# Mixture of experts, top-8 attention, mixture of experts: another order of work in attention, shared ScalarE function sets, and one program for all four stages

**Profile.** How to read it: one execution, slowest core, us unless ns; L and a number is a source line. 1 busy time by engine, 2 the same in 40 slices (tenths; PEclk the granted TensorE clock), 3 DMA queues, 4 the chain that set the end, 5 groups by cost and what they waited for, 6 DMA issues and landing times. The chain is left out here.

```text
span 2252.3 us, 33134 instructions; the slowest of 8 cores (2213.6 to 2252.3 us)
## 1 busy us (share of the span) xinstructions
PE 1765.7 (78%) x13850; PEld 1267.2 (56%) x13882; DVE 670.2 (30%) x1371; ACT 705.0 (31%) x1132; POOL 590.0 (26%) x510
## 2 busy tenths in 40 slices
PE   2129999899999999444556664189989899999997
PEld 1117776677767777222323332067867667776765
DVE  6252221222212222034554444412212122221222
ACT  8302232222322222054544564022322222232221
POOL 2022222222222311125332233133232223222321
PEclk9999999999999999767777777589999999999999
DMA  9837799997989980491332005959999999999941
GB/s 232 179 56 135 146 176 170 175 173 146 175 167 183 165 155 20 129 203 51 89 75 52 29 33 105 185 108 160 168 157 172 156 172 156 165 171 164 178 71 22
DMA packets 69957, 305.44 MB, mean 136 GB/s; under 512 B 30635, under 2 KB 30635, under 8 KB 57520
## 3 DMA queue, kind: packets, MB, share of 16 engines
q0 software_dynamic: 57712, 268.71, 67.5%
q1 hardware_dynamic: 12096, 34.61, 4.4%
HBM read 915.70 MB, written 67.11 MB: 436 GB/s over the span
## 5 line engine op out<-in xcount | busy, mean ns | idle before, releaser
L913 PE MATMUL ps<-arena 128*128 128x0 bf16 x4096 | 539.6, 275 | 49.6 <-DVE arena L1001 47.3
L920 PE MATMUL ps<-arena 128*128 128x0 bf16 x4096 | 537.5, 275 | 0.0
L948 PE MATMUL psc<-arena 128*128 128x0 bf16 x3072 | 529.6, 334 | 0.0
L1001 DVE TENSOR_TENSOR arena<-ps,arena 128x512 bf16<-128x512 f32 (+1 forms) x512 | 284.2, 557 | 718.9 <-PE ps L920 635.2
L913 PEld LDWEIGHTS ps<-arena 128*128 128x128 bf16 x4096 | 396.1, 99 | 109.5 <-DVE arena L1001 53.9
L920 PEld LDWEIGHTS ps<-arena 128*128 128x128 bf16 x4096 | 403.1, 99 | 51.0
L948 PEld LDWEIGHTS psc<-arena 128*128 128x128 bf16 x3072 | 258.0, 98 | 265.3 <-issue 0.3
L977 ACT ACTIVATE arena<-ps 128x512 bf16<-128x512 f32 (+1 forms) x512 | 249.1, 490 | 505.0 <-PE ps L913 465.7
L986 ACT ACTIVATE arena<-psc,cs 128x512 f32<-128x512 f32 x96 | 66.0, 687 | 544.7 <-PE psc L948 485.9
L227 POOL DMA_INDIRECT arena<-w,idx x128 | 127.1, 993 | 417.2 <-PE ps L920 292.1
L1008 DVE TENSOR_SCALAR arena<-psc,cs 128x512 f32<-128x512 f32 x96 | 72.0, 751 | 507.8 <-PE psc L948 449.8
(11 more groups left out here) (247 smaller groups left out, 1119.9 us busy)
## 6 DMA issues: line engine op xcount, KB each, us to landing
arena<-w POOLq DMA_DIRECT2D x12, 2048.0 KB
arena<-x SPq DMA_DIRECT2D x32, 512.0 KB, 11.0
arena<-yrows POOLq DMA_DIRECT2D x32, 512.0 KB, 7.5
xnrows<-arena SPq DMA_DIRECT2D x32, 256.0 KB, 9.4
y<-arena SPq DMA_DIRECT2D x16, 512.0 KB, 2.6
arena<-w,idx POOLq DMA_INDIRECT x192
arena<-xnrows,gidx POOLq DMA_INDIRECT x96
yrows<-arena,sidx POOLq DMA_INDIRECT x48
```

What stands on the lines that cost most here:

```text
L913: mm = t.matmul(pa[:, 0:cap].shape_from_register(shape(r, ab)), w[:, dc * 128:(dc + 1) * 128], x[:, dc * cap:(dc + 1) * cap].shape_from_re ...
L920: mm = t.matmul(pb[:, 0:cap].shape_from_register(shape(r, ab)), w[:, 1024 + dc * 128:1024 + (dc + 1) * 128], x[:, dc * cap:(dc + 1) * cap] ...
L948: mm = t.matmul(ps[4 + 2 * (y % 2) + half].shape_from_register(size), m.h[:, f * 512 + n * 128:f * 512 + (n + 1) * 128], m.w2[place2(r, f ...
L1001: v.tensor_tensor(m.h[:, c * 512:c * 512 + N], ps[2 * (n % 2) + 1][:, 0:N], m.sil[n % 3][:, 0:N], ALU.mult).then_inc(m.s_h, 1)
```

**Starting point.**

| | before |
|---|---|
| median of 3 runs | 2227.02 us (2224.95 to 2239.92) |
| profiled execution | 2253.99 us, span of its slowest core 2252.3 us |
| spans of the 8 cores | 2213.6 to 2252.3 us |
| mean granted TensorE clock, by die | 0.918 and 0.919 |
| busy TensorE, VectorE, ScalarE, GpSimd | 78%, 30%, 31%, 26% |
| expert stages: first and last work of TensorE (second stage) | last at 924.2 us (first stage), from 1469.3 us (second) |
| attention: first statistics of VectorE, routing begins | 969.3 us, 1401.1 us |

**Reference program.**

```python
x = x + 0.5 * ffn(layernorm(x))
x = x + attn(layernorm(x))
x = x + 0.5 * ffn(layernorm(x))

def ffn(x):                                  # 8 experts of 2048, the two best per token
    probs = softmax(x @ gate_w.T)
    weights, idx = top_k(probs, 2); weights /= weights.sum()
    return sum_k weights_k * ((silu(x @ w1[idx_k].T) * (x @ w3[idx_k].T)) @ w2[idx_k].T)

def attn(x):                                 # x is the normalized x
    sim = x @ x.T / sqrt(D), only s < t
    A = the 8 largest of each row of sim
    score = (x @ W_q.T) @ (x @ W_k.T).T / sqrt(32), -1e9 outside A
    msg = softmax(score) @ x
    blended = mix * x + (1 - mix) * msg
    return gelu(blended * gain + bias) * scale
```

**Change tried.** In attention the order of the parts inside a step is another on TensorE, ScalarE, VectorE and GpSimd, and the buffer ties follow it (similarities wait for the message of two turns before instead of three). ScalarE loads one function set that holds both Ln and Exp, by hand, and one for Gelu and one for Silu. The tiles of x for attention lie where no weights of the last expert row lie, so eight of them are read during that row; the ring of weight buffers is shifted by four places in the second expert stage for it. The first stage puts its normalized rows where routing has no buffer, and VectorE does not wait for their stores. The four stages are one block. Both w2 pieces of an expert stage's first row are read early, right behind the w13 pieces, and these early reads are split at 4096 elements.

The diff without its changes of indentation, cut:

```diff
+def place13(nth, r, k):
+    return (4 * nth + P13 * r + k) % RING13
...
-        self.xn1 = self.xnb[0:2] + [x.bitcast(BF16)[:, 0:D] for x in self.xt[0:14]]
+        self.xn1 = self.xnb[0:2] + [x.bitcast(BF16)[:, half * D:(half + 1) * D]
+                                    for x in self.xt[0:7] for half in range(2)]
-        self.q = vbf(32768, T)
...
-        self.x1 = [vf32((65536 if i < 8 else 155648) + 4096 * i, D) for i in range(NX1)]
+        self.x1 = [vf32((32768 if i < 8 else 155648) + 4096 * i, D) for i in range(NX1)]
+        self.q = vbf(65536, T)
...
+def early13(g, m, nth, k):
+    return g.dma_start(out=m.w13[place13(nth, 0, k)], in_=m.d_w13[k * 128:(k + 1) * 128, :],
+                       max_dma_last_dim=EARLY)
...
 def route_gpsimd(g, m, r, nth):
...
-    early2(g, m, 1).then_inc(m.s_w2[place2(0, 1)], 16)
...
 # first stage, GpSimd
-            early2(g, m, 0).then_inc(m.s_w2[place2(0, 0)], 16)
+        for k in range(P2):
+            early2(g, m, 0, k).then_inc(m.s_w2[place2(0, 0, k)], 16)
...
 # first stage, VectorE
             v.wait_ge(s_itop, NT)
-            for b in range(10, NT):
-                v.wait_ge(s_row[b], 16)
             v.wait_ge(s_const, 17)
             route_vector(v, m, r, 0)
...
 # first stage, ScalarE
+        a.preload_act_table_set(LN_EXP)
...
 # expert stage, GpSimd
+        if nth == 1:
+            for i in range(NX1):
+                g.wait_ge(m.s_out[i], 32 if i < 5 else 16)
...
 # expert stage, ScalarE
+        a.preload_act_table_set(SILU)
...
 # attention, SyncE
+        sync.wait_ge(m.s_p3, NF * (2 * NR - 2))
         for b in range(NX1):
+            if slot[b] < 8:
+                sync.dma_start(out=m.x1[slot[b]], in_=m.d_x[of(b), :]).then_inc(s_x[b], 16)
+        sync.wait_ge(m.s_yp, first_tile(2 * NR))
+        sync.wait_ge(m.s_put[2], 16 * (first_tile(2 * NR) // 3))
+        for b in range(NX1):
+            if slot[b] >= 8:
                 sync.dma_start(out=m.x1[slot[b]], in_=m.d_x[of(b), :]).then_inc(s_x[b], 16)
...
-            for i in range(NX1):
-                sync.wait_ge(s_out[i], 32 if i < 5 else 16)
...
 # attention, ScalarE
+            if s == 0 or 0 <= s - 7 < NT:
+                c.preload_act_table_set(LN_EXP)
...
+                c.preload_act_table_set(GELU)
                 c.activation(m.ge, m.tb, AF.Gelu).then_inc(s_gelu, 1)
...
 # attention, TensorE: messages (s-6)
-                    t.wait_ge(s_sime, sim0[min(a + 4, NT)])
+                t.wait_ge(s_sime, sim0[min(a + 3, NT)])
...
 # attention, TensorE: similarities (s-3)
-                        if a >= 4:
-                            t.wait_ge(s_tb, 2 * (a - 3))
+                    if a >= 3:
+                        t.wait_ge(s_tb, 2 * (a - 2))
...
 # build_program
-        first_stage(nc, es, m)
-        ffn(nc, es, m, 0)
-        attention(nc, es, m)
-        ffn(nc, es, m, 1)
+        stages = [first_stage(nc, es, m), ffn(nc, es, m, 0), attention(nc, es, m),
+                  ffn(nc, es, m, 1)]
+        with nc.Block() as block:
+            @block.sync
+            def _(sync):
+                stages[0]["sync"](sync)
+                stages[2]["sync"](sync)
...
```

More of the change, by code:

```diff
@@ L39 @@
 LEAST = 96
+EARLY = 4096
+LN_EXP = "natural_log_exp_and_others"
+SILU = "silu_and_others"
+GELU = "gelu_and_others"
 ORDER = list(range(1, NT)) + [0]
@@ L50, in first_tile, with place2, loads_before @@
     return 6 * (g // 2) + 2 * (g % 2)
[L53 to L59, removed]
+def place13(nth, r, k):
+    return (4 * nth + P13 * r + k) % RING13
+def place2(nth, r, k):
+    return (P2 * r + k) % RING2
+def loads_before(place, per, nth, r, k):
+    at = place(nth, r, k)
+    return sum(3 if rr == 0 else 2 for n in range(nth + 1) for rr in range(r if n == nth else NR)
+               for kk in range(per) if place(n, rr, kk) == at)
 def loaded13(nth, r, ab, k):
-    return 16 * (loads_before(RING13, P13, nth, r, k) + ab + (2 if r == 0 else 1))
+    return 16 * (loads_before(place13, P13, nth, r, k) + ab + (2 if r == 0 else 1))
 def loaded2(nth, r, ab, k):
-    return 16 * (loads_before(RING2, P2, nth, r, k) + ab + (2 if r == 0 else 1))
+    return 16 * (loads_before(place2, P2, nth, r, k) + ab + (2 if r == 0 else 1))
 def sems(nc, es, stage, names):
@@ new lines, in scalar_program @@
+    def scalar_program(a):
+        a.preload_act_table_set(LN_EXP)
+        a.wait_ge(s_lm, 16)
+        a.activation(m.scal[:, 5:6], m.scal[:, 0:1], AF.Exp, scale=-1.0).then_inc(s_sca, 1)
+        a.wait_ge(s_sc, 4)
+        a.activation(m.scal[:, 7:8], m.scal[:, 6:7], AF.Exp).then_inc(s_sca, 1)
+        a.wait_ge(s_sc, 6)
+        a.activation(m.scal[:, 7:8], m.scal[:, 7:8], AF.Ln).then_inc(s_sca, 1)
+        a.wait_ge(s_const, 8)
+        for t in range(NT + 2):
+            if t < NT:
+                a.wait_ge(s_mv, t + 1)
+                a.activation(m.rs[:, t:t + 1], m.mv[:, 2 * t + 1:2 * t + 2], AF.Ln,
+                             bias=m.eps).then_inc(s_ln, 1)
+                a.wait_ge(s_ln, t + 1)
+                a.activation(m.rs[:, t:t + 1], m.rs[:, t:t + 1], AF.Exp,
+                             scale=-0.5).then_inc(s_rs, 1)
+            if t >= 2:
+                b = t - 2
+                a.wait_ge(s_tr, b + 1)
+                if b >= 2:
+                    a.wait_ge(s_gate, b - 1)
+                a.activation(m.xnf[b % 2], m.psb[b % 2], AF.Copy).then_inc(s_tev, 1)
+        route_scalar(a, m, r)
@@ new lines, in gpsimd_program, with next13, next2, landed13 @@
+    def gpsimd_program(g):
+        def next13(r, k):
+            piece13(g, m, nth, r, 0, k).then_inc(m.s_w13[place13(nth, r, k)], 16)
+        def next2(r, k):
+            piece2(g, m, nth, r, 0, k).then_inc(m.s_w2[place2(nth, r, k)], 16)
+        def landed13(r, k):
+            g.wait_ge(m.s_w13[place13(nth, r, k)], loaded13(nth, r, 0, k))
+        def landed2(r, k):
+            g.wait_ge(m.s_w2[place2(nth, r, k)], loaded2(nth, r, 0, k))
+        def rows_of(r, ab, n):
+            slot = 2 * ab + n
+            gather(g, m, slot, tiles_of(r, ab)[n]).then_inc(m.s_xg[slot], 16)
+        def result(r, ab, n):
+            y0 = first_tile(first + 2 * r + ab)
+            y = y0 + n
+            if nth == 1 and r + ab > 0 and n == 0:
+                for z in range(y0 - tiles(ab + 1), y0):
+                    g.wait_ge(m.s_put[z % 3], 16 * (z // 3 + 1))
+            g.wait_ge(m.s_ya, y + 1)
+            g.wait_ge(m.s_yd, y + 1)
+            put(g, m, nth, y % 3, tiles_of(r, ab)[n]).then_inc(m.s_put[y % 3], 16)
+        def after(block, chunks):
+            g.wait_ge(m.s_p3, NF * block + chunks)
+        def again13(r, k):
+            piece13(g, m, nth, r, 1, k).then_inc(m.s_w13[place13(nth, r, k)], 16)
+        def again2(r, k):
+            piece2(g, m, nth, r, 1, k).then_inc(m.s_w2[place2(nth, r, k)], 16)
+        if nth == 1:
+            for i in range(NX1):
+                g.wait_ge(m.s_out[i], 32 if i < 5 else 16)
+        g.wait_ge(m.route[nth].ready2, 1)
+        for k in range(P2):
+            g.wait_ge(m.s_w2[place2(nth, 0, k)], loaded2(nth, 0, -1, k))
+            next2(0, k)
+        for n in range(4):
+            rows_of(0, 1, n)
+        for r in rows:
+            ga = first + 2 * r
+            gb = ga + 1
+            more = r + 1 < NR
+            if r > 0:
+                g.wait_ge(m.s_yp, first_tile(ga))
+                next2(r, 1)
+            if more:
+                after(ga, 2)
+                next13(r + 1, 0)
+                after(ga, 3)
+                rows_of(r + 1, 0, 0)
+            after(ga, 4)
+            again13(r, 0)
+            if more:
+                after(ga, 6)
+                rows_of(r + 1, 0, 1)
+            after(ga, 8)
+            again13(r, 1)
+            if more:
+                after(ga, 10)
+                landed2(r, 1)
+                next13(r + 1, 1)
+            after(ga, 12)
+            again13(r, 2)
+            after(ga, 16)
+            again13(r, 3)
+            result(r, 0, 0)
+            if more:
+                landed13(r + 1, 0)
+                next2(r + 1, 0)
+            result(r, 0, 1)
+            g.wait_ge(m.s_yp, first_tile(gb))
+            after(gb, 1)
+            again2(r, 0)
+            after(gb, 3)
+            again2(r, 1)
+            if more:
+                after(gb, 4)
+                landed13(r + 1, 1)
+                next13(r + 1, 2)
+                after(gb, 6)
+                rows_of(r + 1, 1, 0)
+                after(gb, 8)
+                landed2(r + 1, 0)
+                next13(r + 1, 3)
+                for n in range(1, 4):
+                    after(gb, 8 + 2 * n)
+                    rows_of(r + 1, 1, n)
+            for n in range(4):
+                result(r, 1, n)
+        for y in range(first_tile(first + 2 * NR) - 4, first_tile(first + 2 * NR)):
+            g.wait_ge(m.s_put[y % 3], 16 * (y // 3 + 1))
@@ new lines, in scalar_program, with keep @@
+    def scalar_program(a):
+        def keep(g, n):
```

(205 more changed lines are left out.)

1217 lines of the change are left out of this document (473 added, 744 removed).

**Predicted.** Expert stages stay bound by TensorE; attention is bound by no engine but by one serial chain per step. Savings of 115, 23, 27 and 18 us sum to 183, on 2227: 2044; predicted 2045 us, range 1990 to 2105.

**Outcome.** Run time went down by 7.6%.

The changed kernel takes 2063.39 us (median) against 2233.47 us for the kernel before: ratio 0.924, 95% interval 0.920 to 0.928. In each of these medians one of four executions ran in a slower state of the chip; it is left out of the ratio, and the other three of the kernel before have the median 2227.02 us from which the forecast starts. The profiled execution's slowest core spans 2061.4 us.

A forecast was written before the change was run, and what follows sets the result against it.

The forecast's parts named there:

- a serial chain: Attention, each step: message eviction to Exp, then the similarity evictions TensorE waits for, 39.0 of its 47.6 us.
- steps 7 to 14 and 15 to 18: Attention before the change: the first group 25.8 us per step, the second 30.2 us; estimated 17 early and 21 late.
- The order helps: Attention: similarities last, so one tile's maximum and mask run beside the next tile's messages; no size of its own.
- Two table loads per step instead of five: Attention: two loads of 1.28 us left per step; ScalarE then needs about 9 to 12 us.
- twelve steps: Attention: 8 x 8.8 + 4 x 9.2 = 107 us saved.
- the drain: End of attention: about 8 us saved, added to 107 us for 115 us.
- 23 us are saved: Behind the first expert stage: of 32.8 us without compute, some 10 left with eight tiles read early and no barrier.
- 27 us earlier: First stage: routing waits 33.2 us for stores of normalized rows; the gather still needs those, so 27 us taken.
- 18 us are saved: Ahead of the second expert stage: gather waits for stores, block end costs 15.9 us; 18 taken, weights sharing the queue.
- the four terms: Whole kernel: savings of 115 us in attention, 23 behind the first expert stage, 27 ahead of it, 18 ahead of the second.

**Why the prediction was right, and where its steps missed.**

The forecast was 2045 us (1990 to 2105), from 2227 us before; the changed kernel took 2063.39 us, a ratio of 0.924 (0.920 to 0.928). **The main cause is attention, which fell from 432 to 317 us, and in it the order of the parts of a step.** The new order with the old table loads takes 341.5 us, so it alone is worth 90 us; the shared function sets alone, on the old order, are worth 40 us (391.6 us); both together give 115 us. They overlap by 16 us, likely because both shorten the same chain.

- *No engine bounds attention; a serial chain through Gelu, residual, statistics, Ln, Exp and evictions does.* Right. Steps 7 to 13 fell from 26.3 to 16.9 us with the same work on TensorE, and on the slowest core of each kernel the similarities' wait from 47.6 to 0.5 us (in the mean of the 8 cores from 48.0 to 3.0 us). (The windows called steps 7 to 14 and 15 to 18 in the forecast hold, by the width of the tile, steps 6 to 13 and 14 to 17.)
- *The order helps since the similarities run beside the maximum and the mask.* At most a part of it: 35 of the 90 us are left for that. One swap on VectorE in the kernel before, the statistics of the new tile ahead of the residual of an old one, leaves similarities, maximum and mask where they were and takes 55 us off attention (377.5 us). In the old order ScalarE's Ln for the new tile, and behind it in its program the evictions that TensorE waited for, stood behind Gelu and the residual: evictions began 10.0 us behind Gelu's start, with the swap 5.3 us. So the larger part of the order's 90 us is this place of the statistics. The forecast named the chain but not this place, so that it had the size of attention's gain right is in part luck. How the other 35 us divide among messages, scores and similarities was not taken apart.
- *Two table loads per step instead of five make the steps 17 and 21 us long, 115 us in all.* Right in size: 16.9 and 21.4 us, 114.7 us. Inside it two misses cancel: the late steps had taken 28.6 us and not 30.2, so the eleven steps 7 to 17 gave 94 us where the forecast had 107 for twelve steps, and the drain behind them gave 14 us and not 8. 51 loads of 1.283 us are gone, 65 us of ScalarE, but they are worth 24 us in the new order and 40 us in the old one, so the others stood where nothing waited for ScalarE. The Trainium skill, page "ScalarE: Activation LUTs", section "Table sets: the hidden batching unit", says that Ln and Exp need one load with the set that holds both; the trace agrees, with 17 loads for Ln and Exp in the 27 steps.
- *Behind the first expert stage 23 us are saved by reading eight tiles of x early.* Right in size, 47.0 to 24.4 us; with all reads put back it is 39.4 us. Missed: on four of the cores, among them the slowest, the first expert stage is 10.7 us longer with the early reads, with one wait of 8 to 14 us in its last row, so that over these two stretches the reads leave about 4 of their 15 us there. As a whole the kernel took 2086.93 us with the reads put back, ratio 0.932 (0.924 to 0.939); in that run the later stretches, which the edit leaves alone, were 4 and 7 us longer, for a reason that is open.
- *The first expert stage starts 27 us earlier, as its token gather still waits for the stores of the normalized rows.* Too small: 36.6 us, from 160.5 to 123.9 us. The forecast let routing move and kept the stores as the limit. The stores no longer held it: GpSimd waited for the gather's indices and not for them. The limit that the runs show is GpSimd's queue: with ScalarE's table loads placed automatically again, routing began 25 us later and the expert stage at 125 us, within 1 us.
- *From the routing to the second expert stage 18 us are saved, by the block end that is gone and by earlier stores.* Wrong: 3.5 us. GpSimd's two waits there, 48.3 us for the stores and 15.9 us at the block's end, did go, but TensorE's own wait went from 40.7 us only to 35.2 us: it is now for the gathered tokens, which stand in GpSimd's queue behind six pieces of early weights, 2048 KB each. With the two w2 pieces of them issued behind the gathers the tokens came 22 us earlier, and the stage was longer by 25 us: the time was 2065 us. The failed step is to have taken waits that end last today as the cost, without asking what ends next: the same bytes had to come first in every version.

By luck, 14.5 us too much at the second expert stage's start and 9.6 us too little at the first one's nearly cancelled: the four terms, 183 us in the forecast, measured 177 us in the profiles. From the 2227 us that the forecast began with, the median moved by 164 us.

How the stores came early is seen in the DMA view. Issue to landing of the normalized rows in the stretch behind attention, before and after (KB each, us):

```profile
xnrows<-arena SPq DMA_DIRECT2D x3, 256.0 KB, 30.2
```

```profile
xnrows<-arena SPq DMA_DIRECT2D x4, 256.0 KB, 4.6
```

The change splits the early weight reads at 4096 elements. The Trainium skill, page "DMA: Bandwidth & Descriptors", section "Queues, rings and completion order", says that a DMA engine takes turns between its queues a packet at a time; the shorter landings of SyncE's stores beside GpSimd's weights agree with it, and GpSimd's own gathers, which stand in the queue of the weights, waited as shown above. No run changed the split alone, so that the split is what brought the stores forward is argued.

**What to carry to other kernels.**

Where every engine waits in turn, write down for each engine which old tile's work stands in its program ahead of what the next engine waits for; moving the statistics of a new tile ahead of the residual of an old one was worth 55 us here, more than the 40 us of 51 table loads removed in the same kernel. A removed wait is worth only what lies between it and the next one: before counting a start as earlier, add up the bytes that must have landed by then and see whose queue they stand in. Reads put into a stretch that "has room" should be checked on every core, as their place in the queue may cost on those cores that still need weights.

**What the runs showed of the hardware.**

**A VectorE instruction slowed by GpSimd.** The normalization of a tile (TENSOR_SCALAR, 128x1024, bf16 from fp32) took 0.81 to 0.85 us in the mean before and 1.8 us after, with the same shapes. In attention of the changed kernel:

```profile
L1189 DVE TENSOR_SCALAR arena<-arena,mv,rs 128x1024 bf16<-128x1024 f32 x16 | 29.2, 1823 | 4.1 <-ACT rs L1241 4.1
...
L1204 DVE TENSOR_SCALAR arena<-arena,mv,rs 128x1024 bf16<-128x1024 f32 x16 | 27.5, 1722 | 0.6 <-ACT rs L1250 0.6
...
L1158 DVE SCALAR_TENSOR_TENSOR arena<-arena,scal 128x1024 f32<-128x1024 f32 x16 | 24.7, 1543 | 40.4 <-ACT arena L1314 40.4
```

The residual, in turn, fell from 2.62 to 1.54 us, so VectorE's sum hardly moved (670 to 684 us). In the new order the message eviction releases GpSimd's sum just ahead of the normalization (core 5):

```profile
1091.67 2.35 POOL L1107 TENSOR_TENSOR arena<-arena 128x1024 f32<-128x1024 f32 x1 [12.05 <-DVE arena L1172]
...
1091.96 2.62 DVE L1189 TENSOR_SCALAR arena<-arena,mv,rs 128x1024 bf16<-128x1024 f32 x1
```

It ends 0.56 us after GpSimd's. The Trainium skill, page "SBUF — State Buffer", section "Who interferes with whom", says that such a VectorE instruction and a GpSimd one can exclude each other for a whole instruction, by who comes first; the trace agrees with 2.62 us beside 0.81 us. All 8 cores of the two profiles show it: in the changed kernel 192 of the 256 normalizations in attention run beside a GpSimd operation and take 1.99 us in the mean, the other 64 take 0.92 us. The residual takes 2.8 us in the mean beside a GpSimd operation (112 of 128 before, 24 of 128 after) and 1.3 us alone, in both kernels, which is why it fell. What this costs the step was not measured.

**The clock behind a short wait.** After TensorE's wait of 5.68 us in the kernel before, the granted clock was 0.50 for the first 3.44 us of similarities, the lower level of 1.2 GHz; with the swap, after a wait of 1.32 us, it stayed at 1.00, the level of 2.4 GHz:

```profile
1225.06:1228.50 3.44, 3.44 (x9) 1.23 (x10) 0.00 (x0) 0.44 (x1) 0.00 (x0) 0.50 0.02 5
```

```profile
1168.90:1171.20 2.30, 2.30 (x18) 1.35 (x19) 0.00 (x0) 0.80 (x2) 0.26 (x1) 1.00 0.11 37
```

The same 16 products took 4.45 and 2.35 us. So 4.36 us of waiting removed gave back 6.46 us on TensorE, 2.10 us of them by the clock.
